# Three groups of setup loads, a last layer norm on ScalarE, and count products with their own wait

### What is the reference?

```python
# 1: attention, 16 query heads of 32, one key and value head, rotated queries and keys
x = layernorm(x + attn(x, Wq, Wk, Wv, Wo))
# 2: state-space mixer over a context (4, 16, 256), seen as (4, 512, 256), gated by x
u   = silu(causal_conv(in_proj(ctx), taps=4) + conv_b)
dt, Bm, Cm = split(x_proj(u));  dt = softplus(dt_proj(dt) + dt_b);  A = -exp(A_log)
state = state * exp(dt * A) + (dt * u) * Bm;  y = (state @ Cm + D * u) * silu(x)
x = layernorm(x + y)
# 3: grouped attention (16 heads, 4 key heads of 128), then 8 experts, the best 2 of each token
h = x + attn2(rmsnorm(x));  tok = rmsnorm(h)
x = layernorm(h + sum over the 2 experts e of w_e * (silu(tok @ wg_e) * (tok @ wu_e)) @ wd_e)
# layernorm(v) = (v - mean) / sqrt(var + 1e-5), over the last axis of 512
```

### Which lines change?

The setup loads form three groups with semaphores of their own: what the mixer's input products and taps need (with the context), what the fold needs, and the rest, which TensorE, ScalarE and VectorE wait for later in their streams. The exponential of A and its negation move behind the products for dt. In the second block, the two matrices of the counting products get a semaphore of their own. The last layer norm is applied by ScalarE as hid * rstd + shifted, with shifted = -mean * rstd from two more GpSimd operations.

```diff
--- before.py
+++ after.py
@@ -217,6 +217,7 @@
 
 
         loaded, folded, wq1_stored = sem("loaded"), sem("folded"), sem("wq1_stored")
+        first_in, rotation_in = sem("first_in"), sem("rotation_in")
         xT_in, x_in, cT_in = sem("xT_in"), sem("x_in"), sem("cT_in")
         wring_in = [sem(f"wring_in{i}") for i in range(SLOTS)]
         bc_in = [sem(f"bc_in{i}") for i in range(RING)]
@@ -288,17 +289,18 @@
         def counted(engine, b):
             return {per: engine.snap(b * per) for per in PERS}
 
+        FIRST = [(win, a["win"].rearrange("(k p) n -> p k n", p=P)), (cT, a["cT"][0].rearrange("(k p) t -> p k t", p=P)),
+                 (convw, a["convw"].rearrange("(c p) j -> p c j", p=P)), (convb, a["convb"])]
+        ROTATION = [(wring[:, 2], a["wq1"].rearrange("(k p) n -> p k n", p=P)), (cos1, a["cos1"]), (sin1, a["sin1"])]
         CONST = [
+            (wk1, a["wk1"].rearrange("(k p) n -> p k n", p=P)), (wv1, a["wv1"].rearrange("(k p) n -> p k n", p=P)),
+            (xpw, a["xpw"].rearrange("(c p) r -> p c r", p=P)), (dtw, a["dtw"]), (dtb, a["dtb"]),
+            (a_neg, a["alog"].rearrange("(c p) n -> p c n", p=P)), (shift, a["shift"]),
             (ident, a["ident"]), (ident_bf, a["ident_bf"]), (mask_bf, a["mask_bf"]), (iota8, a["iota8"]),
-            (cos1, a["cos1"]), (sin1, a["sin1"]), (cos2, a["cos2"]), (sin2, a["sin2"]),
-            (wring[:, 2], a["wq1"].rearrange("(k p) n -> p k n", p=P)), (wk1, a["wk1"].rearrange("(k p) n -> p k n", p=P)),
-            (wv1, a["wv1"].rearrange("(k p) n -> p k n", p=P)), (win, a["win"].rearrange("(k p) n -> p k n", p=P)),
-            (convw, a["convw"].rearrange("(c p) j -> p c j", p=P)), (convb, a["convb"]),
-            (xpw, a["xpw"].rearrange("(c p) r -> p c r", p=P)), (dtw, a["dtw"]), (dtb, a["dtb"]),
-            (shift, a["shift"]), (a_neg, a["alog"].rearrange("(c p) n -> p c n", p=P)), (dskip, a["dskip"]),
-            (anw, a["anw"]), (fnw, a["fnw"]), (gatew, a["gatew"].rearrange("(k p) e -> p k e", p=P)),
+            (cos2, a["cos2"]), (sin2, a["sin2"]),
             (qnw, wide(a["qnw"].rearrange("(o s f) -> o s f", o=1, s=2), 0, P)),
             (knw, wide(a["knw"].rearrange("(o s f) -> o s f", o=1, s=2), 0, P)),
+            (dskip, a["dskip"]), (anw, a["anw"]), (fnw, a["fnw"]), (gatew, a["gatew"].rearrange("(k p) e -> p k e", p=P)),
         ]
         wo1 = a["wo1"].rearrange("(k p) n -> p k n", p=P)
         kvw = a["kvw2"].rearrange("(k p) n -> p k n", p=P)
@@ -411,10 +413,14 @@
                             slot(i)
 
             sp.sem_inc(stored, 1)
+            sp.sem_inc(cT_in, 16)
+            for dst, src in FIRST:
+                sp.dma_start(dst[:], src).then_inc(first_in, 16)
+            for dst, src in ROTATION:
+                sp.dma_start(dst[:], src).then_inc(rotation_in, 16)
+            sp.dma_start(xT[:], a["xT"][0].rearrange("(k p) t -> p k t", p=P)).then_inc(xT_in, 16)
             for dst, src in CONST:
                 sp.dma_start(dst[:], src).then_inc(loaded, 16)
-            sp.dma_start(cT, a["cT"][0].rearrange("(k p) t -> p k t", p=P)).then_inc(cT_in, 16)
-            sp.dma_start(xT[:], a["xT"][0].rearrange("(k p) t -> p k t", p=P)).then_inc(xT_in, 16)
             chunk(1, wo1)
             sp.wait_ge(folded, FOLDS)
             sp.dma_start(wq1_dram, wring[:, 2]).then_inc(wq1_stored, 16)
@@ -765,13 +771,13 @@
                                         lambda k: gatew[:, k, :], ND)
                 lg_ps.by(last)
 
-            pe.wait_ge(loaded, 16 * len(CONST))
-            pe.wait_ge(ready0, 1)
+            pe.wait_ge(first_in, 16 * len(FIRST))
             restart()
             wait, wait1 = waits(pe, fixed(-1))
             come_in, x_dbl, delta, slot, end = mixer(wait, wait1, 0)
             for c in range(NC):
                 come_in(c)
+            pe.wait_ge(loaded, 16 * len(CONST))
             project1(wait, wait1, 0)
             x_dbl()
             for c in range(NC):
@@ -1040,9 +1046,6 @@
                 wait(lsub, 1)
                 lexp.by(go(pr8[:], lg[:], ACT.Exp))
 
-            act.wait_ge(loaded, 16 * len(CONST))
-            go(a_neg[:], a_neg[:], ACT.Exp).then_inc(aexp, 1)
-            act.wait_ge(ready0, 1)
             restart()
             wait, wait1 = waits(act, fixed(-1))
             pad, silu, x_dbl, delta, fall, factor, slot = mixer(wait, wait1)
@@ -1053,11 +1056,14 @@
             project1(wait, wait1, range(HB))
             keys1(wait, wait1)
             x_dbl()
+            act.wait_ge(loaded, 16 * len(CONST))
             for c in range(NC):
                 delta(c)
+            go(a_neg[:], a_neg[:], ACT.Exp).then_inc(aexp, 1)
             fall(0)
             for k in range(NF):
                 factor(0, k)
+            act.wait_ge(ready0, 1)
             first_attention(wait, wait1, 0, lambda u: unit_steps(u, False), slot)
             with act.Fori(0, B - 1) as b:
                 restart()
@@ -1372,7 +1378,7 @@
                 assert vs2.n == V_STEPS2, vs2.n
 
 
-            v.wait_ge(loaded, 16 * len(CONST))
+            v.wait_ge(rotation_in, 16 * len(ROTATION))
             for k in range(ND):
                 w4 = wring[:, 2, k, :].rearrange("p (h s f) -> p h s f", h=H1, s=2)
                 r14, r24 = (r[:].rearrange("p (h s f) -> p h s f", h=H1, s=2) for r in (rope1, rope2))
@@ -1382,21 +1388,22 @@
                 v.wait_ge(folded, 4 * k + 3)
                 tt(wring[:, 2, k, :], rope1[:], rope2[:], ALU.add).then_inc(folded, 1)
                 v.wait_ge(folded, 4 * k + 4)
+            restart()
+            wait, wait1 = waits(v, fixed(-1))
+            taps, absolute, fold, inputs, finish, slot = mixer(wait, wait1, 0)
+            v.wait_ge(first_in, 16 * len(FIRST))
+            for c in range(NC):
+                taps(c)
+            v.wait_ge(loaded, 16 * len(CONST))
             for w, c_, s_ in ((qnw, cq, sq), (knw, ck, sk)):
                 for s in range(2):
                     own = wide(w[:, s:s + 1, :], 1, NT)
                     other = wide(w[:, 1 - s:2 - s, :], 1, NT)
                     tt(c_[:, :, s, :], cos2, own, ALU.mult)
                     stt(s_[:, :, s, :], sin2, (-1.0, 1.0)[s], other, ALU.mult, ALU.mult)
+            absolute(0)
             v.wait_ge(aexp, 1)
             ts(a_neg[:], a_neg[:], -1.0, None, ALU.mult).then_inc(ready0, 1)
-            v.wait_ge(ready0, 1)
-            restart()
-            wait, wait1 = waits(v, fixed(-1))
-            taps, absolute, fold, inputs, finish, slot = mixer(wait, wait1, 0)
-            for c in range(NC):
-                taps(c)
-            absolute(0)
             for k in range(NF):
                 fold(0, k)
             inputs(0)
@@ -1556,8 +1563,9 @@
         yo = sb("yo", [P, 2, D])
         minus_half = sb("minus_half3", [P, NT])
         stat, mv, rstd = sb("stat3", [P, NTT, 6]), sb("mv3", [P, NTT, 2]), sb("rstd3", [P, NTT])
+        shifted = sb("shifted", [P, NTT])
         ps = ctx.enter_context(nc.psum_tensor("ps3", [P, 8, 512], F32))
-        const_in, route_in = sem("const3_in"), sem("route_in")
+        const_in, route_in, counts_in = sem("const3_in"), sem("route_in"), sem("counts_in")
         weights_in = [sem(f"weights_in{e}") for e in range(E)]
         chosen_ok, count_ps, step_ok, owner_ok = (sem(n) for n in ("chosen_ok", "count_ps", "step3_ok", "owner_ok"))
         value_ok, place_ok, index_ps, index_ok = (sem(n) for n in ("value_ok", "place_ok", "index_ps", "index_ok"))
@@ -1565,11 +1573,12 @@
         gathered, added = [sem(f"gathered{i}") for i in range(XIN)], sem("added")
         tk_ps, tk_out, g_ps, u_ps, silu_ok, mid_ok = (sem(n) for n in ("tk_ps", "tk_out", "g_ps", "u_ps", "silu_ok", "mid_ok"))
         hT_ps, hT_out, yo_ps, yo_ok = (sem(n) for n in ("hT_ps3", "hT_out3", "yo_ps", "yo_ok"))
-        half_ok, mv3, eps_ok, rstd3, ln_ok = (sem(n) for n in ("half3_ok", "mv3_ok", "eps3_ok", "rstd3_ok", "ln_ok"))
+        half_ok, mv3, eps_ok, root_ok, rstd3, ln_ok = (sem(n) for n in ("half3_ok", "mv3_ok", "eps3_ok", "root_ok", "rstd3_ok", "ln_ok"))
         hid_in = [sem(f"hid_in{i}") for i in range(NTT // 2)]
         out_stored = sem("out_stored")
 
-        CONST = [(tri, a["tri"]), (ones, a["ones"]), (steps, a["steps"]), (blocks, a["blocks"]), (iota_bf, a["iota_bf"]),
+        COUNTS = [(tri, a["tri"]), (ones, a["ones"])]
+        CONST = [(steps, a["steps"]), (blocks, a["blocks"]), (iota_bf, a["iota_bf"]),
                  (place_no, a["place_no"]), (tile_no, a["tile_no"]), (ident, a["ident"]), (fnw, a["fnw"])]
 
         block = ctx.enter_context(nc.Block())
@@ -1581,6 +1590,8 @@
         @block.sync
         def _(sp):
             sp.dma_start(route[:].rearrange("p (b t) r -> p b t r", b=B), route_dram.rearrange("b p t r -> p b t r")).then_inc(route_in, 16)
+            for dst, src in COUNTS:
+                sp.dma_start(dst[:], src).then_inc(counts_in, 16)
             for dst, src in CONST:
```

(24 more changed lines are left out.)

### What does the profiler show before the change?

One profiled execution on the slowest core, in us unless ns is written; L12 is line 12 of the kernel. 1 busy time (PEld: TensorE's weight loads), 2 busy tenths in 40 slices (PEclk: granted clock), 3 DMA queues, 4 the chain that ended last, 5 costly groups with the idle time before them and its releaser, 6 DMA issues. The chain is left out here.

```text
span 2541.9 us, 31383 instructions
## 1 busy us (share of the span) xinstructions
PE 2189.8 (86%) x8143; PEld 1147.8 (45%) x8143; DVE 1436.7 (57%) x2383; ACT 1068.8 (42%) x3031; POOL 632.6 (25%) x620
## 2 busy tenths in 40 slices
PE   4876788999998889999979899999789996799994
PEld 2322244554544445545434455444345554455552
DVE  3799865776477557764775667647743332311113
ACT  1554235544364354543743644436434443122221
POOL 0244321333212213332222223322220000133332
PEclk9698799999989899999999999999989998799997
DMA  4444312333422114343321133342211101743335
GB/s 141 149 149 153 129 51 75 119 114 136 146 92 76 59 69 131 110 141 133 101 84 61 59 125 125 133 135 96 70 50 34 34 1 60 254 102 65 67 67 157
DMA packets 99888, 257.33 MB, mean 101 GB/s; under 512 B 13313, under 2 KB 14849, under 8 KB 99025
## 3 DMA queue, kind: packets, MB, share of 16 engines
q1 hardware_dynamic: 90960, 234.69, 27.6%
q0 software_dynamic: 8736, 20.45, 4.4%
HBM read 230.85 MB, written 24.79 MB: 101 GB/s over the span
## 5 line engine op out<-in xcount | busy, mean ns | idle before, releaser
L1437 POOL TENSOR_TENSOR hc<-st,bcr 128x512 f32<-128x512 f32 x256 | 361.8, 1413 | 1051.3 <-DVE st L1147 964.2
L1147 DVE TENSOR_TENSOR_SCAN st<-dA,dBu 128x512 f32<-128x512 f32 x256 | 345.6, 1350 | 31.1 <-ACT dA L836 1.5
L454 PE MATMUL ps<-wring,xT 128*128 128x512 f32 x768 | 343.9, 597 | 0.9 <-ACT xT L920 0.9
L492 PE MATMUL ps<-hc,ident 128*128 128x512 f32 x512 | 285.8, 654 | 18.7 <-POOL hc L1437 7.8
L454 PE MATMUL ps<-wring,attnT 128*128 128x512 f32 x640 | 280.2, 593 | 11.6 <-DVE attnT L1173 6.3
L454 PEld LDWEIGHTS ps<-wring,xT 128*128 128x128 f32 x768 | 144.2, 191 | 181.1 <-issue 179.3
L674 PE MATMUL ps<-kv,qT 128*128 128x512 f32 (+3 forms) x512 | 181.3, 472 | 42.7 <-ACT prob L969 40.4
L449 PE MATMUL ps<-ident,prob 128*128 128x128 f32 x1280 | 196.5, 282 | 21.9 <-ACT turned L888 8.5
L836 ACT ACTIVATE dA<-dtv,a_neg 128x512 f32<-128x512 f32 x256 | 185.1, 727 | 63.8 <-DVE st L1147 63.8
L1644 PE MATMUL ps<-wgu,xT 128*128 x624 | 201.3, 466 | 4.5 <-issue 2.4
L1142 DVE TENSOR_TENSOR dBu<-du,bcr 128x512 f32<-128x512 f32 x256 | 200.4, 783 | 6.2 <-DVE qrot L1272 0.7
(11 more groups left out here) (201 smaller groups left out, 3013.5 us busy)
## 6 DMA issues: line engine op xcount, KB each, us to landing
bcr<-bc_scratch SPq DMA_DIRECT2D x256, 512.0 KB, 3.7
wring<-in_qw SPq DMA_DIRECT2D x16, 1024.0 KB, 5.0
wring<-in_ow SPq DMA_DIRECT2D x16, 1024.0 KB, 6.8
wgu<-in_wgu SPq DMA_DIRECT2D x8, 1408.0 KB, 6.7
wring<-in_kvw SPq DMA_DIRECT2D x8, 1024.0 KB, 8.7
xT<-in_xT SPq DMA_DIRECT2D x4, 1024.0 KB, 7.1
wring<-in_wo SPq DMA_DIRECT2D x4, 1024.0 KB, 7.1
wring<-wq_scratch SPq DMA_DIRECT2D x4, 1024.0 KB, 8.7
```

Of the source, the lines that this page charges most:

```text
L454: last = mm(dst, lhs(k), rhs(k), start=(k == 0), stop=(k == n - 1))
L492: ya_ps.by(mm(ps[:, 7, :], ident[:], hc[:, i % HRING, :], start=(n == 0), stop=(n == NS - 1)))
L1147: scan_ok.by(nc.vector.tensor_tensor_scan(st[:, i % RING, :], dA[:, i % AHEAD, :], dBu[:, i % 2, :], 0.0, ALU.mult, ALU.add))
L1437: hc_ok.by(tt(hc[:, i % HRING, :], st[:, i % RING, :], bcr[:, i % RING, 1, :], ALU.mult))
```

### How long did it take before?

| | |
|---|---|
| time, median of 3 runs | 2547.83 us |
| profiled execution, its time and span | 2543.69 us, 2541.9 us |
| TensorE, VectorE, ScalarE, GpSimd busy | 86%, 57%, 42%, 25% |
| mean granted TensorE clock | 0.937 |
| granted TensorE clock, 0 to 63 us; 63 to 86 us; 86 to 110 us | 1.00; 0.64; 0.57 |
| issue to landing in setup: query weights 1 MB, win 512 KB, cT 512 KB | 6.0, 7.0, 5.2 us |
| issue to landing in setup: cos1, sin1, 256 KB each | 2.7, 2.9 us |
| folded weights, 1 MB: store, read back | 3.9, 4.8 us |
| final loads and stores, 8 of 512 KB each: median to landing | 7.7, 3.4 us |

### Did it help?

Faster: a run takes 0.65% less time than it did.

Five runs each: 2533.76 us after (2531.78 to 2534.79) against 2547.83 us before (2545.32 to 2553.85). The ratio is 0.9935, 95% interval 0.9919 to 0.9952, so 14.1 us less by the medians. The two profiled executions differ by less, 2534.11 against 2543.69 us: the one of before was faster than all five timed runs of before.

A forecast was written before the change was run, and what follows sets the result against it. In all three places engines were taken to wait for loads or one another, not for TensorE throughput. Gains of 11.2 + 2.3 + 2.0 = 15.5 us gave 2532.3 us; predicted 2532, range 2525 to 2539.

The forecast's parts named there:

- the three places: Setup, counting products and end of the kernel, where engines wait for loads or one another: 11.2, 2.3 and 2.0 us.
- Setup: Before the query projection: smaller first loads start it near 29.5 us, 13 us earlier; 11.2 us stay after givebacks.
- The clock term: At the query projection: it follows an idle stretch of TensorE, so 1.5 us of the earlier start is given back.
- everything after hangs on the projection: After the setup: all later work follows the query projection's start, so 11.2 us of its lead stay.
- Counting products: Second block: products, scan and two subtractions run before the last constant lands; VectorE's comparison moves from 2159.35 to 2157.0, gaining 2.3 us.
- The end: Last norm: normalizations leave VectorE's stream, statistics end near 2529.7 instead of 2533.2; last tile and store come 2 us earlier.
- The bad case: Projection and products behind it (24 us) at TensorE's lower clock after idling: 22 us more, 2554 us; slower given 0.02.

### Why was the prediction right, and which of its terms were off?

The kernel went from 2547.83 to 2533.76 us; 2532 was predicted, in a range of 2525 to 2539. The direction and the three places were right, but that the sum came out so close is in part luck, because two misses cancelled: the setup gave 7.5 us in the profiled executions and not the 11.2 predicted, the second block 8.3 and not 4.3.

**The main cause, outright.** The 14 us come in two parts of like size. One is in the setup: the fold and the input products no longer wait for every constant, and the query projection starts at 34.05 us and not at 42.57. With this part alone the kernel took 2543.36 us against 2548.44 (medians), ratio 0.9970 (0.9957 to 0.9982). The other is the second block: with its own wait for the counting products and the last norm on ScalarE, and the old setup, the kernel took 2541.84 us against 2548.44, ratio 0.9979 (0.9968 to 0.9991). The two ratios multiply to 0.9949, inside the interval of the whole change beside the same runs (0.9928 to 0.9954). The traces price the second part at 8.3 us: 23.39 to 20.99 us from the routes to the first gather, 342.2 to 340.5 from there to the statistics, 25.7 to 21.5 from there to the end. They price the first at 7.5 us in the pair of profiled executions. The sum of 15.8 us is more than the 14.1 measured; the four rows between the two parts took 2063.0 us in the trace before and 2068.9 in the one after, of which more below.

**Setup, the term that was mis-sized (the projection 13 us earlier was forecast, 8.5 measured).** The prediction added 3.9 us for the store of the folded weights and 4.8 us for reading them back, and had the projection at 29.5 us. The fold was where it was forecast (11.22 us to about 19.7; 11.5 to 20 forecast), and the read back took 5.0 us. The store took 8.7 us. The load of 1 MB of output weights was issued at 16.66 us before, 11.3 us ahead of the store; it is now issued at 19.81, 0.55 us ahead of it, because the queue issues all the late constants first and the store comes earlier. With that load issued behind the read back, the store took 4.05 us and the projection started at 28.66 us. The Trainium skill, on the page "DMA: Bandwidth & Descriptors" under "Queues, rings and completion order", says that on each DMA engine the descriptors of one issuing queue are consumed in ring order; the trace agrees, as the 1 MB load landed at 26.6 us and the store issued behind it at 29.05. The runs do not tell this order from a plain sharing of the DMA engines by the two transfers. The duration of a transfer was taken from a place where nothing of size stood ahead of it. The trace before already held the warning: of the two 1 MB loads issued 0.51 us apart there, the row's own xT and the output weights, the first took 7.4 us and the second 9.5.

**The clock term (1.5 us given back) was right in kind.** TensorE stands 7.8 us before its fourth input product and 6.8 us before the projection. The granted clock was 0.50 in that product, 0.54 from 34 to 38 us, near the lower of its two levels (1.2 GHz of 2.4), and 1.00 from 38 us on, and the projection took 15.78 us against 13.90, 1.9 us more. About half of that came back before the first scores, because the second pair of products for dt took 1.12 us and not 2.07; so the 8.5 us at the start of the projection were 7.5 at the first scores. With products that keep TensorE busy through the last wait the clock was 1.00 and the projection took 13.90 again. The last wait alone is not the cause: with the output weights loaded late it was only 1.53 us, and the projection took 16.05 us. The Trainium skill, on the page "TensorE: Matmul & The Clock Gate" under "What's actually happening", has the array at 1.2 GHz when it has stood idle; the trace agrees, with the 0.50 and 0.54 above. The prediction treated the cost as fixed, and it is not: the projection took 15.78, 16.90 and 15.44 us in three executions of the kernel after, whose first scores came at 77.71, 79.53 and 77.57 us. In one execution of the kernel with the setup part alone they came at 83.44; its projection took 16.99 us and its product for dt, B and C 6.37 us and not 3.63. What sets this from one execution to the next was not found.

**That everything after hangs on the projection**, as the prediction had it, held as far as the runs can tell. In the first pair of traces the lead shrank from 7.5 us to 1.6 us over the four rows, but with the old setup in place that stretch took 2063.0 us in one kernel and 2070.2 in another, against 2068.5 to 2068.9 in three executions of the kernel after, 2066.1 with the output weights loaded late, where the rows start earliest, and 2072.9 with the setup part alone. TensorE was busy for 1818.1 us of the shortest and 1826.4 us of the longest, in the same records. So the difference goes with TensorE's pace, which varies from one execution to the next, and not with the start; with one trace of most kernels, a loss of a microsecond or two is not excluded.

**Counting products (2.3 us forecast).** From the load of the routes to the first gather 23.39 us became 20.99, a gain of 2.4 us. It came as forecast: products, scan and two subtractions run ahead of the landing that the comparison waits for.

**What was not forecast: about 1.8 us among the first experts.** The third set of gate and up products took 4.27 us before and 4.32 with the setup part alone, and 2.63 in all six traces that have the counting products' own wait: three executions of the kernel after, the kernel with the second block's part alone, the kernel with the output weights loaded late, and the one with extra products before the projection. The stretch from the first gather to the statistics was 342.2 and 342.6 us in the first two, and 340.2 to 340.5 in the six. The granted clock around it was 0.79 before and 1.00 after. The only part of the change that lies ahead of this place and is common to the six is that wait. That its shift puts the products on the other side of a clock step is inferred, since nothing was run that moves it by other amounts.

**The end (2.0 us forecast, 4.2 measured in the pair).** The step was right: VectorE's normalizations leave its stream, and the statistics take 12.8 us from the first to the last and not 17.1. The sizes were off, most on the cheap side. The two extra GpSimd operations cost about 0.5 us and not 1.0; its power took 1.03 us and not 1.27; ScalarE took 2.93 us for four tiles, more than the 2.4 of the forecast. So the last tile is ready 17.77 us after the first statistics and not 20.93, 3.2 us earlier. The last 1.0 us is in the final store, which ends 3.7 us after the last tile and not 4.7; that the stores start earlier and fewer are left at the end fits this, and was not tried apart. From the first statistics to the end it is 21.5 to 21.8 us in all six traces with the new norm, but with the old one 25.7 in the kernel before and 25.0 in the one with the setup part alone, so the gain is 3.2 to 4.2 us. Whether ScalarE's share or the statistics that no longer wait did more was not tried apart.

**The bad case** of the prediction, the lower clock through the projection and all behind it (24 us of work, 2554 us), did not come. Something of that kind is seen in the execution of the setup part alone that took 2551.4 us: its first scores were 5.7 us later than those of the kernel after.

### What carries over to other kernels?

When a wait for all loads is split into groups, list everything that the queue issues between the old wait and the new one. A transfer on the critical path that moves earlier can land right behind a large load that used to be long gone; here that took 4.6 us of a 13 us gain, and moving one line gave it back in the trace. Price a transfer by what stands ahead of it in its new place, not by its old duration. And a kernel whose runs spread by some microseconds needs the same stretch from several executions before a loss in a trace is put down to the change: one stretch of 2070 us took anything from 2063 to 2073 us.

### What did the runs show of the hardware that was not expected?

- A granted clock printed as 1.00 can stand over slow products where the engine has only just begun: the first four input records before took 3.70 us of a stretch that the profile gives as 1.00, and later fours took 1.98.

```profile
30.80:34.60 3.80, 3.70 (x4) 1.18 (x4) 0.06 (x1) 0.00 (x0) 0.00 (x0) 1.00 0.53 157
```

- The counting products run 3.3 us earlier after the load of the routes, what follows them 2.4 us, and the clock of products some 35 us behind them is another: 4.27 and 4.32 us for eight records in two traces without the earlier products, 2.63 in six with them.
- The same setup gave first scores anywhere from 77.57 to 83.44 us in four executions, while the start of the projection (33.70 to 34.19 us) hardly moved; the projection (15.44 to 16.99 us) and the products behind it made the difference.
- A wait of only 1.53 us ahead of the projection went with 16.05 us for its 32 records, hardly less than waits of 6.8 to 7.4 us (15.44 to 16.99 us); the granted clock was 0.50 already in the four records ahead of the wait.
